# Reordering a kernel's opening and the passage between its two stages

## The diff under test

The loads of three small inputs move from the head of ScalarE's queue to SyncE's queue behind the adjacency. On TensorE the opening's dummy matmuls are given in several groups (`warm`), two of batch 0's j products stand ahead of the degrees, and the other six products stand inside the branch, whose arms change places. Part of the centring, all of the adjacency's high part and the sums for the flag go from VectorE to ScalarE, the flag itself to GpSimd, and the first statistics move back. In the loop, VectorE's `low_x` moves ahead of the second `add_x1`. At the loop's end GpSimd scatters half of batch B-3 ahead of the last addition. In the passage 68 dummies start at the table, in place of 22 that wait for the first row tile.

```diff
-            pe.wait_ge(s_ident, 1)
-            keep_busy(10, idle_ps, early=True)
+            def warm(n):
+                for _ in range(n):
+                    pe.matmul(warm_ps, ones_b[:], ones_b[:].unsqueeze(1).to_broadcast([P, NT, P]), start=True, stop=True)
+            pe.wait_ge(s_ones_b, 1)
+            warm(7)
...
             m.then_inc(s_wgm, 1)
+            warm(5)
...
             m.then_inc(s_gbg, 1)
-            pe.wait_ge(s_adjh, NT)
...
+            warm(4)
...
-            for t in range(NT):
-                proj(0, t)
+            def first_batch(parts):
+                proj_j(0, 2)
+                degrees_across()
+                proj_j(0, 3)
+                for t in range(NT):
+                    proj_i(0, t)
+                steps(parts)
+
+            proj_j(0, 0)
+            proj_j(0, 1)
+            degrees_high()
+            warm(5)
+            count_large()
+            degrees_low()
             pe.wait_ge(s_bigi, 1)
...
-            with pe.If(large > 0):
-                steps([0, 1])
+            with pe.If(large < 1):
+                first_batch([0])
             with pe.Else():
-                steps([0])
+                first_batch([0, 1])
...
-            pe.wait_ge(s_rt, 32)
-            keep_busy(22)
+            keep_busy(68)
             transpose_rows(0)
...
# ScalarE
-            for j in range(HALF):
-                act.wait_ge(s_adj[0], 16)
+            for j in range(NT):
+                act.wait_ge(s_adj[j // HALF], 16)
                 act.activation(adj_h[:, j, :], adj_i[:, j, :], ACT.Copy).then_inc(s_adjh, 1)
-            act.wait_ge(s_dps, 1)
-            act.activation(deg_row[:], deg_row_ps[0:32, :], ACT.Copy).then_inc(s_degr, 1)
-            act.activation(deg_w[:], deg_row_ps[:], ACT.Copy).then_inc(s_degw, 1)
+            for h in range(2):
+                half = slice(h * HALF * S, (h + 1) * HALF * S)
+                act.activation(stage[:, 1, half], stage[:, 0, half].bitcast(U32), ACT.Copy, accum_out=big[:, h:h + 1]).then_inc(s_big, 1)
...
+            evict_j(0, 0)
+            evict_j(0, 1)
+            act.wait_ge(s_dps, 1)
+            act.activation(deg_row[:], deg_row_ps[0:32, :], ACT.Copy).then_inc(s_degr, 1)
+            evict_j(0, 2)
+            act.activation(deg_w[:], deg_row_ps[:], ACT.Copy).then_inc(s_degw, 1)
+            evict_j(0, 3)
             high_x(1)
...
# VectorE, the loop
-                if s < B:
+                if 1 <= s < B:
                     low_mj(s, 1)
+                if 1 <= s < B - 1:
+                    low_x(s + 1)
                 if 1 <= s <= B:
                     add_x1(s - 1, 1)
                     statistics2(s - 1, 0)
-                if s + 1 < B:
-                    low_x(s + 1)
...
# GpSimd, the loop's end
+            scatter_rows(B - 3, range(HALF))
+            add_mi(B - 1, 1)
+            scale2(B - 2)
+            scatter_rows(B - 3, range(HALF, NT))
+            scale2(B - 1)
+            scatter_rows(B - 2)
+            scatter_rows(B - 1)
```

More of the change, by code:

```diff
@@ L70, in moe_gnn_kernel @@
         idle_ps = zt_ps[:, TILE:]
+        warm_ps = zt_ps[:].rearrange("p (t n) -> p t n", t=NT)
         gwt_ps = [pi_ps[0], pi_ps[1], pj_ps[0], pj_ps[1]]
-        wg_mean_ps = zt_ps[:, 0:E]
-        bias_gate_ps = zt_ps[:, E:2 * E]
+        wg_mean_ps = misc_ps[:, 0:E]
+        bias_gate_ps = misc_ps[:, E:2 * E]
         deg_row_ps = ao_ps[0]
@@ L181, in moe_gnn_kernel @@
         s_small = sem("small_inputs_loaded")
-        SMALL = 4
+        SMALL = 3
         s_b2 = sem("b2_loaded")
@@ L191, in moe_gnn_kernel @@
         s_gws = sem("gnn_weight_sums")
-        s_gwc = sem("gnn_weights_centred")
+        s_gbl = sem("gnn_bias_columns_loaded")
+        s_ones_b = sem("ones_bf16_written")
+        s_gwc = [sem(f"gnn_weights_centred{i}") for i in range(2)]
         s_wgm = sem("gate_weight_means")
@@ L328, in _ @@
                              adj_t[h * HALF * P:(h + 1) * HALF * P].rearrange("(t p) s -> p t s", p=P)).then_inc(s_adj[h], 16)
+            sp.dma_start(gb[:, E:], gnn_b.unsqueeze(0).to_broadcast([P, D])).then_inc(s_small, 16)
+            sp.dma_start(bg_sb[:], bg.unsqueeze(0).to_broadcast([P, E])).then_inc(s_small, 16)
+            sp.dma_start(b1_t[:], b1_cols).then_inc(s_small, 16)
             load_x_transposed(1)
@@ L406, in _ @@
             m.then_inc(s_wgm, 1)
+            warm(5)
+            pe.wait_ge(s_ident, 1)
             pe.wait_ge(s_wgc, 1)
-            pe.wait_ge(s_gwc, 4)
             for c in (2, 3, 0, 1):
+                pe.wait_ge(s_gwc[1 - c // KD], KD)
                 for o in range(KD):
@@ L419, in _, with degrees_high, degrees_low, degrees_across @@
             m.then_inc(s_gbg, 1)
-            pe.wait_ge(s_adjh, NT)
[L421 to L434, removed]
+            warm(4)
+            def degrees_high():
+                pe.wait_ge(s_adjh, NT)
+                for j in range(NT):
+                    pe.matmul(deg_row_ps[:], ones_r[:], adj_h[:, j, :], start=(j == 0), stop=False)
+            def degrees_low():
+                pe.wait_ge(s_adjl, NT)
+                for j in range(NT):
+                    m = pe.matmul(deg_row_ps[:], ones_r[:], adj_l[:, j, :], start=False, stop=(j == NT - 1))
+                m.then_inc(s_dps, 1)
+            def degrees_across():
+                pe.wait_ge(s_degr, 1)
+                for i in range(NT):
+                    m = pe.transpose(deg_col_ps[:, i * 32:(i + 1) * 32], deg_row[:, i * P:(i + 1) * P], ident[0:32, 0:32])
+                m.then_inc(s_dct, 1)
+            def count_large():
+                pe.wait_ge(s_big, 3)
+                pe.wait_ge(s_gb, 1)
+                pe.matmul(big_ps, big[:, 2:3], ones_f[:], start=True, stop=True).then_inc(s_bigp, 1)
+            def proj_j(b, t):
                 n = NT * b + t
-                tokens = slice(t * P, (t + 1) * P)
                 if t == 0:
@@ L439, in proj, with proj_i, products @@
                 if n == 0:
-                    pe.wait_ge(s_gwl, 2 * KD + 1)
[L441 to L452, removed]
+                    pe.wait_ge(s_gwl, KD)
+                if n >= 2:
+                    pe.wait_ge(s_mjl, n - 1)
+                products(b, t, pj_ps[t % 2][:, 0:GX], KD, GX).then_inc(s_pj, 1)
+            def proj_i(b, t):
+                n = NT * b + t
+                if n == 0:
+                    pe.wait_ge(s_gwl, 2 * KD + 1)
+                if n >= 2:
+                    pe.wait_ge(s_xg, n - 1)
+                products(b, t, pi_ps[t % 2][:, 0:GX + E], 0, GX + E).then_inc(s_pi, 1)
+            def products(b, t, bank, first, width):
+                tokens = slice(t * P, (t + 1) * P)
+                k = 0
+                for d in range(KD):
+                    for xpart, gws in ((xt_h, (gw_h, gw_l)), (xt_l, (gw_h,))):
+                        for gw in gws:
+                            m = pe.matmul(bank, xpart[b % 2][:, d, tokens], gw[:, first + d, 0:width],
+                                          start=(k == 0), stop=(k == 3 * KD - 1))
+                            k += 1
+                return m
             def agg(b, i, parts):
@@ L493, in steps @@
                         if s < B:
-                            proj(s, t)
+                            proj_j(s, t)
+                            proj_i(s, t)
                         if t == 2 and 2 <= s < B:
@@ L574, in _ @@
             act.dma_start(wg_sb[:], wg_cols).then_inc(s_wg, 16)
[L575 to L578, removed]
+            act.dma_start(gb_cols[:], gnn_b_cols).then_inc(s_gbl, 16)
             def high_x(b):
@@ L584, in high_x, with evict_j @@
                 act.activation(xt_h[b % 2][:], xt[b % 2][:], ACT.Copy).then_inc(s_xth, 1)
-            def evict(b, t):
-                n = NT * b + t
-                act.wait_ge(s_pj, n + 1)
+            def evict_j(b, t):
+                act.wait_ge(s_pj, NT * b + t + 1)
                 if t == 0:
@@ L594, in evict, with evict_i @@
                                scale=rs1[b % 2][:, t:t + 1]).then_inc(s_mjh, 1)
-                act.wait_ge(s_pi, n + 1)
+            def evict_i(b, t):
+                act.wait_ge(s_pi, NT * b + t + 1)
                 if t == 0:
@@ L608, in number_tokens @@
                                token_no[:, b * NT:(b + 1) * NT].unsqueeze(2), ACT.Copy).then_inc(s_no, 1)
+            act.wait_ge(s_gws, KD + 1)
+            for o in range(KD):
+                act.activation(gw_c[:, o, 0:D], gw_n[:, o, 0:D], ACT.Identity,
+                               bias=gw_mean[:, 2 * o:2 * o + 1]).then_inc(s_gwc[1], 1)
             high_x(0)
@@ L615, in _ @@
             act.activation(gw_h[:, 0:KD, GX:], wg_c[:], ACT.Copy).then_inc(s_gwh, 1)
-            for j in range(HALF):
-                act.wait_ge(s_adj[0], 16)
+            for j in range(NT):
+                act.wait_ge(s_adj[j // HALF], 16)
                 act.activation(adj_h[:, j, :], adj_i[:, j, :], ACT.Copy).then_inc(s_adjh, 1)
-            act.wait_ge(s_dps, 1)
```

(82 more changed lines are left out.)

## The program it belongs to

```python
def gnn(x, adj, W, b):                       # x: layer norm of the input
    mi = einsum('bkd,od->bko', x, W[:, :256])
    mj = einsum('bkd,od->bko', x, W[:, 256:])
    a = adj.astype(x.dtype)
    return a.sum(axis=1)[None, :, None] * (mi + b) + einsum('ij,bjo->bio', a, mj)

def ffn(x, W1, b1, W2, b2, Wg, bg):          # x: layer norm of the sum
    idx = argmax(x @ Wg + bg, axis=-1)
    for e in range(8):
        y = relu(x @ W1[e] + b1[e]) @ W2[e] + b2[e]
        out = where(idx == e, y, out)
    return out

x = x + gnn(layernorm(x), adj, W, b)
x = x + ffn(layernorm(x), W1, b1, W2, b2, Wg, bg)
```

## Where the time went without the edit

| what | value |
| --- | --- |
| time, median of 3 runs | 474.5 us (474.18 to 476.09) |
| the profiled execution's own time | 476.05 us |
| its span | 474.3 us |
| TensorE matmul, busy | 429.6 us (91%) |
| VectorE, busy | 326.6 us (69%) |
| GpSimd, busy | 321.5 us (68%) |
| ScalarE, busy | 245.3 us (52%) |
| granted TensorE clock, mean | 0.972 |

### Profiler output for the unedited kernel

How to read it: one execution, slowest core, us unless ns; L and a number is a source line. 1 busy time by engine, 2 the same in 40 slices (tenths; PEclk the granted TensorE clock), 3 DMA queues, 4 the chain that set the end, 5 groups by cost and what they waited for, 6 DMA issues and landing times.

```text
span 474.3 us, 12219 instructions
## 1 busy us (share of the span) xinstructions
PE 429.6 (91%) x3437; PEld 418.2 (88%) x3438; DVE 326.6 (69%) x828; ACT 245.3 (52%) x599; POOL 321.5 (68%) x357
## 2 busy tenths in 40 slices
PE   8579999999999999950999999999999999999991
PEld 8369999999999999950999989999989999899991
DVE  2855987888888888671277776766757787577550
ACT  2254434554444444211576657767656765576660
POOL 3053468988889898875177777767767767677662
PEclk9998999999999999995899999999999999999997
DMA  6662243344444441122364625325235252222110
GB/s 204 252 227 89 91 134 135 135 139 168 173 169 146 143 138 47 46 90 92 92 197 129 200 89 171 112 74 189 72 94 171 76 167 87 67 89 67 43 41 4
DMA packets 40204, 57.48 MB, mean 121 GB/s; under 512 B 4718, under 2 KB 28910, under 8 KB 40176
## 3 DMA queue, kind: packets, MB, share of 16 engines
q1 hardware_dynamic: 28032, 33.75, 22.7%
q0 software_dynamic: 6624, 16.92, 9.9%
q10 hardware_dynamic: 5520, 6.45, 4.2%
HBM read 38.07 MB, written 20.35 MB: 123 GB/s over the span
## 4 chain that ended last, share of the span: by engine, by line
PE 31%; POOL 23%; DMA 16%; issue 15%; DVE 6%; POOLq 4%; SPq 2%; ACT 1%; DVEq 0%; ACTq 0%
DMA rt<-expert_rows 13%; PE ao_ps L470 11%; PE pj_ps L449 9%; PE pi_ps L449 8%; POOL res L1055 8%; POOL out L1035 5%; POOL hl_ L1050 4%; POOL tok_early L1060 3%; DMA xin<-x 2%; POOL expert_rows L1011 2%; PE ao_ps L466 2%; DVE y L941 2%; DMA expert_rows<-filling 1%; POOLq L1047 1%; SPq L361 1%
## 5 line engine op out<-in xcount | busy, mean ns | idle before, releaser
L1035 POOL DMA_INDIRECT out<-y,tok x72 | 75.9, 1054 | 62.6 <-DVE y L941 50.7
L1011 POOL DMA_INDIRECT expert_rows<-x,slot_i x64 | 71.9, 1123 | 21.7 <-issue 20.4
L593 ACT ACTIVATE mj_h<-pj_ps,rs 128x264 fp32r<-128x264 f32 x64 | 30.9, 483 | 79.8 <-PE pj_ps L449 53.0
L675 ACT ACTIVATE hr<-pj_ps,b_t 128x256 f32<-128x256 f32 x72 | 34.3, 476 | 72.0 <-PE pj_ps L538 68.5
L931 DVE TENSOR_TENSOR hl_<-hr,hh 128x256 fp32r<-128x256 f32 x108 | 46.1, 427 | 27.9 <-ACT hh L678 25.1
L470 PE MATMUL ao_ps<-mj_l,adj_h 128*128 128x264 f32 x256 | 65.1, 285 | 0.0
L470 PE MATMUL ao_ps<-mj_h,adj_h 128*128 128x264 f32 x256 | 65.0, 285 | 0.0
L1003 POOL TENSOR_TENSOR x<-xin,mi 128x528 f32<-128x528 f32 x32 | 42.8, 1336 | 19.3 <-ACT xin L602 19.1
L470 PEld LDWEIGHTS ao_ps<-mj_h,adj_h 128*128 128x128 f32 x256 | 48.3, 189 | 0.0
L470 PEld LDWEIGHTS ao_ps<-mj_l,adj_h 128*128 128x128 f32 x256 | 48.1, 188 | 0.0
L553 PE MATMUL ao_ps<-ew_h,hh 128*128 128x256 f32 x152 | 45.5, 300 | 1.6 <-POOL hl_ L1050 1.1
(11 more groups left out here) (183 smaller groups left out, 1436.7 us busy)
## 6 DMA issues: line engine op xcount, KB each, us to landing
rt<-expert_rows SPq DMA_DIRECT2D x38, 260.0 KB
xt<-x_t SPq DMA_DIRECT2D x16, 512.0 KB, 4.7
xin<-x SPq DMA_DIRECT2D x16, 512.0 KB, 3.6
stage<-L_ffn_W ACTq DMA_DIRECT2D x12, 512.0 KB
expert_rows<-filling SPq DMA_DIRECT2D x8, 260.0 KB, 2.9
stage<-L_ffn_W SPq DMA_DIRECT2D x4, 512.0 KB
out<-y,tok POOLq DMA_INDIRECT x72
stage<-adj_t SPq DMA_DIRECT2D x2, 512.0 KB, 11.5
```

The lines of the kernel that those rows point to most:

```text
L675: act.activation(hr[:, c, :], h_ps[c], ACT.Relu, bias=b1_t[:, bass.ds(e * KH + c, 1)]).then_inc(s_hr, 1)
L1011: pool.indirect_dma_start(out=rows, out_offset=bass.IndirectOffsetOnAxis(ap=slot_i[b % 2][:, t:t + 1].bitcast(U32), axis=0), in_=x1[b % X1 ...
L1035: pool.indirect_dma_start(out=out_rows, out_offset=bass.IndirectOffsetOnAxis(ap=tokens.bitcast(U32), axis=0), in_=values, in_offset=None, ...
```

## Timing with the edit

Faster: a run takes 2.5% less time than it did.

| what | before | after |
| --- | --- | --- |
| time, median | 475.29 us (474.5 in the runs known at first) | 462.66 us |
| ratio after to before | | 0.9745, 95% interval 0.9707 to 0.9782 |
| span of the profiled execution | 474.3 us | 462.1 us |
| its own time | 476.05 us | 463.86 us |

One execution of the kernel before was long, 482.57 us: the median before includes it, the ratio leaves it out.

A forecast was written before the change was run, and what follows sets the result against it. The prediction took TensorE to set the pace until the table at about 212 us. From 474.5 us it took 7 for the opening and 1 for the passage, giving 466.5 us, between 461.5 and 471.

The forecast's parts named there:

- TensorE sets the pace up to the table: Until the table at about 212 us, TensorE has almost no idle time in the loop over batches and limits it.
- an earlier start of the loop ends the loop earlier: Loop over batches: what starts it earlier should end it earlier by as much.
- the opening, by 7 us: Work ahead of the loop: 8 us less, 7 kept because VectorE and ScalarE must still deliver batch 0's rows in order.
- the passage, by 1 us: Between loop and first expert transposes: starting 68 dummies at the table saves about zero to 2 us, 1 taken.
- a stall of 3.37 us: Opening, after batch 0's eight products: TensorE stands at the jump to the branch's second arm; most of this goes.
- a slow clock of some 1.5 us: Opening, behind the stall: idle time dropped TensorE's clock, 8 matmuls in two microseconds against 19 later; worth some 1.5 us.
- two of eight products done in idle time: Opening: two of batch 0's products go ahead of the degrees, saving about 2 us.
- 1.5 us for the dummies: Opening: earlier dummies should let batch 0's six remaining products run at full clock, about 1.5 us.
- the clock would fall before the rows came: Passage: if the clock falls again before the rows land, the first expert tile gives about 2 us back.
- two scatters ahead of GpSimd's last addition: Loop's end: they delay that addition, and the choosing behind it, by perhaps 1.8 us.
- x's low part in the loop: Loop: moving it touches VectorE only, which is not the limit there; given nothing.

## Afterwards

### Why the prediction was right, and where its terms were not

The prediction was 466.5 us with a range of 461.5 to 471; the changed kernel takes 462.66 us, 0.9745 of before (0.9707 to 0.9782). It held that TensorE sets the pace up to the table, that an earlier start of the loop ends the loop earlier, and that two things would shorten the way: the opening, by 7 us, and the passage, by 1 us. The direction and these two places were right; the opening's term was too small, and one of its parts, the loads, was missing. By milestones, the changed kernel is 11.1 us ahead when batch 15's aggregation starts (187.42 us against 198.50), where 7 were predicted. From there to the first transposes it gains another 1.2 (2.4 lost up to the last scatter, 3.6 won behind it), where 1 was predicted. The time lies 3.8 us below the forecast and inside the range in part by luck: 2.2 us that the prediction did not foresee were lost inside the loop, and without that loss it would have fallen below 461.5.

**The main cause.** TensorE begins batch 1 at 23.12 us instead of 35.12, and the second stage starts its transposes 3.69 us sooner after the first rows are there; the second stage itself kept its length (245.0 and 245.1 us). Putting back four parts at once (the branch's arms, the place of three small loads, the opening's dummies, the passage's dummies; dummies are matmuls nobody reads, meant to hold the clock up) brought the time to 476.61 us, 1.0044 of before (1.0011 to 1.0077), so the gain needs these parts, and the new order of the work alone carries none. Whether the four would gain as much without the new order no run shows. Put back one at a time, by what the traces show: the arms 7.9 us, the passage's dummies 3.7 us, the loads 3.4 us, the opening's dummies 1.1 us. The times, by their ratios, give 7.9, 2.7, 2.9 and 2.0 us. These are prices within the changed kernel and not shares of the gain: they add up to 16.1 us (15.5 by the ratios) where 12.2 were won in the traces.

**The branch.** The prediction read a stall of 3.37 us and a slow clock of some 1.5 us ahead of batch 1 as the cost of jumping to the second arm. The mechanism was right. With the old arms alone put back in the changed kernel, the jump stalled TensorE for 6.41 us, the clock then fell to 1.2 GHz, and batch 1 came 7.9 us later. During that stall one packet of 0.02 MB moved on the instruction queue, as it did in the stall of the kernel before. The Trainium skill's page "Runtime: NRT & Kernel Launch", section "Instruction fetch mechanics", says that a branch to a target outside the window already fetched waits for a DMA of that code; the packet and the stall in these traces agree, and the length is the traces'. The step that failed is the size: the row before was taken as the price, but the new order brings the jump forward into the time when the opening's loads fill the queues. From the read of the flag to that packet it took 1.9 us in the kernel before (30.2 to 32.1 us, with 205 GB/s moving and falling), 4.6 us with the old arms (16.2 to 20.8, at 388 GB/s) and 5.2 us with all four parts put back (19.3 to 24.5, at 331 GB/s). From the packet to the next product it took 3.0, 2.7 and 2.5 us, so the whole of the extra time lies ahead of the packet. That the full queues hold it up there is read from these three jumps; no run changed the traffic alone.

**The loads.** The prediction gave nothing for moving three small loads behind the adjacency. With them put back ahead, ScalarE got the first transposed batch at 9.69 us instead of 7.35 and the adjacency at 13.67 instead of 10.14, batch 1 started 3.42 us later, and the time was 466.74 us. This term was missing.

**Two products ahead, and the clock of the opening.** The prediction gave 2 us for two of eight products done in idle time and 1.5 us for the dummies. Without the dummies batch 1 starts 1.11 us later: about the size. The two products have no run of their own. With the four parts put back batch 1 starts only 0.6 us earlier than before, behind a stall of 5.96 us where it had been 3.37, so what the two products are worth stays open.

**The passage.** With dummies that waited for the first row tile, 4.94 us passed from the start of its normalising to the transposes; with dummies started at the table it is 1.25 us, and with the old ones put back it was 4.94 us again and the time 466.59 us. The prediction feared that the clock would fall before the rows came and take 2 us back. It did not: 68 dummies ran from 206.60 to 217.16 us, and the transposes and the first expert's matmuls ran at a granted clock of 1.00. That is a close fit, since the rows were ready at 216.84 us. With the branch's old arms the fit was missed: there the 68 dummies ended 3.39 us ahead of the transposes, the clock fell behind these, and the second stage took 246.5 us instead of 245.1. So the fear was sound, and 1.4 us went with it there. TensorE in that kernel, 2 us behind its first transposes:

```profile
226.00:228.00 2.00, 2.00 (x12) 0.50 0.19 36
```

**What was given back.** Of the 13.2 us by which batch 0's aggregation starts earlier, 8.7 were left at the last scatter. Two places hold the 4.5 us. The first is the step from batch 3's aggregation to batch 4's: 14.06 us after, 11.82 before, and 10.7 to 10.8 in the steps around it. There TensorE waits 1.48 us for the choosing on VectorE. That is late because ScalarE waited 4.48 us for the power on GpSimd, which stood behind GpSimd's first four scatters (51.71 to 56.77 us) and an addition. And the clock falls, as these stretches of TensorE after show:

```profile
64.00:66.00 2.00, 2.00 (x13) 0.71 0.84 311
66.00:68.00 2.00, 2.00 (x11) 0.50 0.18 67
```

In the kernel before the wait there was 0.91 us and the clock stayed at 1.00. Ahead of its first scatter GpSimd stood idle for 4.69 us after and 3.47 before, with nothing to wait for that the profile shows, and in both one packet of 0.01 MB moved on an instruction queue (q14) meanwhile. In the other kernels that idle time was 4.67 to 4.90 us and the step 12.5 to 14.1. So a second wait for code, on GpSimd, is a likely part of this loss; no run tests it.

The second is the loop's end. From batch 15's aggregation to the last scatter it takes 21.66 us after and 21.3 to 21.8 in the five kernels that keep the new order, but 19.27 us before and 19.23 in the kernel before with its arms alone swapped. The prediction had 1.8 us for two scatters ahead of GpSimd's last addition, and 2.4 us was lost there. Against the start of batch 15's aggregation the addition starts 1.1 us later than before (188.22 less 187.42, against 198.22 less 198.50), and the scatters of the last two batches start 2.0 us later (12.20 against 10.17 us behind it), as these lines of GpSimd, before and after, show:

```profile
208.67 1.04 POOL L1011 DMA_INDIRECT expert_rows<-x,slot_i  x1 [1.06 <-DVE slot_i L796]
...
199.62 1.04 POOL L1067 DMA_INDIRECT expert_rows<-x,slot_i  x1 [2.52 <-DVE slot_i L846]
```

No run put this order back by itself, so it is likely and not shown that the scatters are all of it.

**x's low part in the loop.** The prediction gave moving it nothing. The steady steps take 10.74 to 10.76 us per batch before and after, which agrees; no run moved it alone.

### What to carry to other kernels

Ask of every branch on the busiest engine where its common arm lies: in these traces the jump past the other arm's code was paid either at the start or at the end, so put it where that engine is not waited for, and, as far as three jumps can tell, when the DMA queues are quiet. Idle time of an engine that counts is worth filling only up to the moment the real work is ready; dummies that start with the data stand in its way, and dummies that end too soon let the clock fall. An early head start can be spent again at the next place that two engines share, so follow it by milestones through to the end.

### What the runs showed of the hardware

The far jump left TensorE idle for 3.4 us where the loads were ending and for 6.0 to 6.4 us amid full queues (331 to 388 GB/s), and the first products behind it took 0.42 us each, against 0.28 later. Where the common arm came first, the jump over the other arm left it idle for 3.56 to 3.96 us behind the loop, at no cost in time: with the old arms it took as long from batch 1's first product to the last scatter (185.57 us against 185.96). The granted clock reads 1.00 in the opening without dummies (7 to 17 us) although the first product took 0.57 us, against 0.36 with them: in these traces the row says little before its first fall, and the length of a matmul says more.
